# A stage of dense tiles merged with a graph layer, its three engines' operations put in a new order and written out round by round

**Profiler page.** How to read it: one execution, slowest core, us unless ns; L and a number is a source line. 1 busy time by engine, 2 the same in 40 slices (tenths; PEclk the granted TensorE clock), 3 DMA queues, 4 the chain that set the end, 5 groups by cost and what they waited for, 6 DMA issues and landing times.

```text
span 4615.4 us, 43836 instructions
## 1 busy us (share of the span) xinstructions
PE 2615.0 (57%) x7625; PEld 1185.4 (26%) x7625; DVE 2632.8 (57%) x4035; ACT 2250.2 (49%) x4035; POOL 2509.5 (54%) x2386
## 2 busy tenths in 40 slices
PE   0334444545522222220177877787778778699997
PEld 0223222112211111110033333333333333233332
DVE  7677775332346655640065556565555655488785
ACT  0245553222223222220077776776677767476674
POOL 7778864777767777757622212221221221477773
PEclk9866665555555555555599999999999999799998
DMA  5245443222222121122222222222222121455541
GB/s 70 78 148 177 172 148 101 63 66 59 61 44 51 36 50 36 46 53 51 53 55 63 56 61 58 56 62 60 61 53 64 53 68 43 112 149 150 149 147 56
DMA packets 360126, 362.71 MB, mean 79 GB/s; under 512 B 229255, under 2 KB 246368, under 8 KB 359902
## 3 DMA queue, kind: packets, MB, share of 16 engines
q1 hardware_dynamic: 265610, 289.02, 20.6%
q0 software_dynamic: 75584, 72.08, 7.5%
q10 hardware_dynamic: 18836, 0.60, 0.3%
HBM read 261.57 MB, written 107.16 MB: 80 GB/s over the span
## 4 chain that ended last, share of the span: by engine, by line
PE 40%; DVE 18%; issue 14%; POOL 13%; ACT 10%; DMA 3%; ACTq 1%; DVEq 1%; SPq 0%; POOLq 0%
PE ps L1762 29%; PE ps L2011 6%; POOL T L920 5%; POOL gat L911 3%; ACT ksign L2141 3%; POOL eca L911 3%; DVE sc L1094 3%; PE ps L1780 3%; DVE ksign L1082 2%; DVE d1s L1109 1%; DVE d1o L1091 1%; DVE d1s L1138 1%; ACT pk L2141 1%; DVE lists L1082 1%; PE ps L1961 1%
## 5 line engine op out<-in xcount | busy, mean ns | idle before, releaser
L911 POOL DMA_INDIRECT gat<-T,idx x596 | 598.7, 1005 | 1267.8 <-PE ps L1961 1065.9
L1786 PE MATMUL ps<-mats,ksign 64*128 64x64 f32 (+1 forms) x540 | 85.9, 305 | 734.2 <-DVE ksign L1082 734.2
L1082 DVE TENSOR_TENSOR ksign<-ps,ksign 128x512 f32<-128x512 f32 (+1 forms) x208 | 141.9, 689 | 609.5 <-ACT ksign L2141 608.4
L1762 PE MATMUL ps<-ksign,mats 128*128 128x512 f32 (+1 forms) x636 | 390.6, 724 | 152.5 <-DVE ksign L1091 99.3
L911 POOL DMA_INDIRECT sc<-in_x,idxo x288 | 325.0, 1129 | 90.1 <-issue 85.4
L1780 PE MATMUL ps<-mats,pk 128*128 128x128 f32 x536 | 120.4, 389 | 445.0 <-DVE pk L1082 242.4
L2141 ACT ACTIVATE ksign<-ps 128x512 f32<-128x512 f32 (+1 forms) x276 | 164.4, 596 | 352.6 <-PE ps L1762 287.6
L920 POOL DMA_INDIRECT out<-ot,idx x196 | 210.7, 1075 | 125.0 <-issue 57.6
L1786 PEld LDWEIGHTS ps<-mats,ksign 64*128 64x128 f32 (+1 forms) x540 | 63.4, 185 | 819.5 <-issue 615.3
L915 POOL DMA_INDIRECT d1x<-X,idx x196 | 236.8, 1208 | 67.0 <-issue 55.5
L911 POOL DMA_INDIRECT eca<-M,idx x196 | 188.9, 964 | 126.3 <-issue 66.4
(11 more groups left out here) (463 smaller groups left out, 7382.9 us busy)
## 6 DMA issues: line engine op xcount, KB each, us to landing
mk<-MK SPq DMA_DIRECT2D x102, 256.0 KB, 3.4
T<-d1o SPq DMA_DIRECT2D x32, 805.7 KB
dn<-T SPq DMA_DIRECT2D x100, 257.8 KB
d1x<-in_x SPq DMA_DIRECT2D x32, 781.2 KB
out<-sc SPq DMA_DIRECT2D x100, 250.0 KB
M<-dn SPq DMA_DIRECT2D x51, 266.0 KB, 10.1
mk<-RW SPq DMA_DIRECT2D x50, 256.0 KB, 3.9
sc<-EAT SPq DMA_DIRECT2D x25, 512.0 KB
```

Of the source, the lines that this page charges most:

```text
L911: pool.indirect_dma_start(out=dest, out_offset=None, in_=table, in_offset=bass.IndirectOffsetOnAxis(ap=index, axis=0)).then_inc(done, 16)
L1082: dve.tensor_tensor(out_, a, b, op).then_inc(done, 1)
L1762: m = pe.matmul(dest, lhsT, rhs, start=(k == 0), stop=(k == len(parts) - 1))
L1786: m = pe.transpose(dest[:, rows * t:rows * (t + 1)], a[0:rows, blk[t]], ident[0:rows, 0:rows])
```

**Starting point.**

| what | before |
|---|---|
| median of 3 runs | 4617.93 us |
| the profiled execution's own time | 4617.23 us |
| its span in the profile | 4615.4 us |
| TensorE busy (matmul) | 2615.0 us, 57% |
| VectorE busy | 2632.8 us, 57% |
| ScalarE busy | 2250.2 us, 49% |
| GpSimd busy | 2509.5 us, 54% |
| first and last load of a dense tile | 2271.9 and 3860.6 us |
| mean granted TensorE clock | 0.762 |

**Reference program.**

```python
def _layernorm(x, axis=-1, eps=1e-05):
    m = jnp.mean(x, axis=axis, keepdims=True)
    v = jnp.var(x, axis=axis, keepdims=True)
    return (x - m) / jnp.sqrt(v + eps)
...
def _L2_gnn_ref(features, W, b, src, dst):
    ...
        msg = (features * norm_out[:, None])[src]
        agg = jax.ops.segment_sum(msg, dst, num_segments=n_nodes)
        return agg * norm_in[:, None]
    ...
    conv_h = features - agg
    h = conv_h @ W.T + b
    return jax.nn.relu(h)

def _L3_gnn_ref(...):
    ...
    out = jnp.concatenate([m, out], axis=-1) @ Wpost + bpost
    gi = out @ Wih + bih
    gh = x @ Whh + bhh
    ...
    r = jax.nn.sigmoid(ir + hr)
    z = jax.nn.sigmoid(iz + hz)
    n = jnp.tanh(i_n + r * h_n)
    return (1.0 - z) * n + z * x
x = _layernorm(x + _L0_gnn_ref(...))
x = _layernorm(x + _L1_gnn_ref(...))
x = _layernorm(x + _L2_gnn_ref(x, L2_gnn_W, L2_gnn_b, src, dst), axis=-1)
x = _layernorm(x + _L3_gnn_ref(...), axis=-1)
```

**Change tried.** The bookkeeping of the order goes from `Steps` (a repeated list, values computed from the round) to `Plan` (each step of each round gets a constant value). Each operation becomes a function of one tile, and a `tail` lists them tile by tile on each engine, in an order taken from a search on a model; operations of the next round's tiles 0 and 1 stand in the list of this round. The rounds are no longer a loop: they are written out, from -1 to 24. The increments of counting semaphores behind the waits on TensorE and SyncE in this stage fall away. The loads of dense tiles on SyncE are ordered tile by tile too. Operations, their sizes, the tiles and PSUM banks and the number of gathers stay. Where the old order implied a wait or put it early, the new one states it at its user: `dense_c3` and no longer the transposition into the other bank waits for the copy to `do`, `l2_z` waits for the previous `relu`, and `unx` for `zg`.

```diff
-        L2 = Pass("l2", ("z", "norm", "center", "var", "h", "out"),
-                  ("pack", "z", "nout", "sq", "ln", "rstd", "relu", "out"),
-                  ("fsel", "srcf", "x2", "msg", "agg", "aggn", "y3"), ("mk", "gat"), L2W)
+        l2_mk = par_sems("s_l2_mk", L2W)
+        l2_gat = par_sems("s_l2_gat", L2W)
+        L2_pe = Plan(sem("s_l2_pe"), DROUNDS, [
+            (("norm", 1), 0), (("z", 1), 0), (("norm", 0), 0), (("z", 0), 0), (("center", 0), 0), (("center", 1), 0),
+            (("var", 0), 0), (("var", 1), 0), (("h", 1), 0), (("h", 0), 0), (("out", 1), 0), (("out", 0), 0)])
+        L2_act = Plan(sem("s_l2_act"), DROUNDS, [
+            (("pack", 0), 0), (("pack", 1), 0), (("nout", 1), 0), (("z", 0), 0), (("z", 1), 0), (("nout", 0), 0),
+            (("sq", 0), 0), (("sq", 1), 0), (("ln", 0), 0), (("rstd", 0), 0), (("ln", 1), 0), (("rstd", 1), 0),
+            (("relu", 0), 0), (("relu", 1), 0), (("out", 1), 0), (("out", 0), 0)])
+        L2_dve = Plan(sem("s_l2_dve"), DROUNDS, [
...
-        def paired(*names):
-            return [(name, g) for pair in (PAIR_A, PAIR_B) for name in names for g in pair]
-
-        R_act = Steps(sem("s_dn_ract"), paired("square", "ln", "rstd"))
-        R_dve = Steps(sem("s_dn_rdve"), paired("sum", "mean", "centered", "sumsq", "norm"))
+        R_act = Plan(sem("s_dn_ract"), DROUNDS, [
+            (("square", 3), 0), (("square", 2), 0), (("ln", 3), 0), (("rstd", 3), 0), (("ln", 2), 0), (("rstd", 2), 0),
+            (("square", 1), 1), (("square", 0), 1), (("ln", 0), 1), (("ln", 1), 1), (("rstd", 0), 1), (("rstd", 1), 1)])
+        R_dve = Plan(sem("s_dn_rdve"), DROUNDS, [
+            (("sum", 3), 0), (("mean", 3), 0), (("centered", 3), 0), (("sum", 2), 0), (("mean", 2), 0),
+            (("centered", 2), 0), (("sumsq", 3), 0), (("sum", 0), 1), (("sumsq", 2), 0), (("norm", 3), 0),
+            (("norm", 2), 0), (("sum", 1), 1), (("mean", 0), 1), (("centered", 0), 1), (("mean", 1), 1),
+            (("centered", 1), 1), (("sumsq", 0), 1), (("sumsq", 1), 1), (("norm", 0), 1), (("norm", 1), 1)])
...
-        D_pe = Steps(sem("s_dn_pe"), paired("z", "h", "c3", "v3", "gr", "gz", "gh", "gi", "c4", "v4", "out"))
-        D_act = Steps(sem("s_dn_act"), paired("z", "relu", "sq3", "ln3", "r3", "r", "zg", "n",
-                                              "sq4", "ln4", "r4", "out"))
-        D_dve = Steps(sem("s_dn_dve"), paired("y3", "x3", "q", "a", "nx", "unx", "y4", "x4"))
+        D_pe = Plan(sem("s_dn_pe"), DROUNDS, [
+            (("z", 0), 0), (("z", 1), 0), (("h", 0), 0), (("h", 1), 0), (("c3", 0), 0), (("c3", 1), 0), (("v3", 0), 0),
+            (("v3", 1), 0), (("gz", 0), 0), (("gr", 0), 0), (("gr", 1), 0), (("gz", 1), 0), (("gh", 0), 0),
...
-            def tail(i, more=True):
-                if more:
-                    dense_in(i + 1, PAIR_A)
-                dense_out(i, PAIR_A)
-                if more:
-                    dense_in(i + 1, PAIR_B)
-                    l2_in(i + 1)
-                dense_out(i, PAIR_B)
+            for g in DG:
+                dense_in(0, g)
+            l2_in(0)
+            dense_in(1, 0)
+            dense_in(1, 1)
+            for i in range(DROUNDS):
+                dense_in(i + 1, 3)
+                dense_in(i + 1, 2)
+                dense_out(i, 1)
+                dense_out(i, 0)
+                dense_in(i + 2, 0)
+                l2_in(i + 1)
+                dense_in(i + 2, 1)
                 l2_out(i)
-            dense_in(0, PAIR_A)
-            dense_in(0, PAIR_B)
-            l2_in(0)
-            over_rounds(sp, tail, DROUNDS - 1)
-            tail(DROUNDS - 1, more=False)
+                dense_out(i, 2)
+                dense_out(i, 3)
...
-            def dense_gates(i, pair):
-                for b, k, name in ((0, 0, "gr"), (1, 1, "gz"), (0, 3, "gh"), (1, 2, "gi")):
-                    for g in pair:
-                        hold_after(D_dve, i, "x3", g)
-                        if name in ("gh", "gi"):
-                            hold_after(D_act, i, ("r", "zg")[b], g)
-                        product(dps[g][b][:, :], [(dg[:, k, :], wd[g][6][:, :])], D_pe.done(name))
...
+            def dense_gr(i, g):
+                if step(i):
+                    wait(D_dve, "x3", g, i)
+                    product(dps[g][0][:, :], [(dg[:, 0, :], wd[g][6][:, :])], D_pe.done(("gr", g), i))
+
+            def dense_gz(i, g):
+                if step(i):
+                    wait(D_dve, "x3", g, i)
+                    product(dps[g][1][:, :], [(dg[:, 1, :], wd[g][6][:, :])], D_pe.done(("gz", g), i))
+
+            def dense_gh(i, g):
+                if step(i):
+                    wait(D_act, "r", g, i)
+                    product(dps[g][0][:, :], [(dg[:, 3, :], wd[g][6][:, :])], D_pe.done(("gh", g), i))
...
+            def l2_z(i, g):
+                if step(i):
+                    wait(L2_act, "pack", g, i)
+                    wait(L2_act, "relu", g, i - 1)
+                    turn(ps[g][0], [pk2[g][:, t, :] for t in range(4)], L2_pe.done(("z", g), i))
+
...
             def tail(i):
-                dense_rows_in(i, PAIR_A)
-                dense_layer2(i, PAIR_A)
-                l2_rows_in(i)
-                dense_gates(i, PAIR_A)
-                l2_centre(i)
-                l2_var(i)
-                dense_norm(i, PAIR_A)
-                dense_rows_out(i, PAIR_A)
-                dense_rows_in(i, PAIR_B)
-                dense_layer2(i, PAIR_B)
-                dense_gates(i, PAIR_B)
-                l2_h(i)
-                dense_norm(i, PAIR_B)
-                l2_rows_out(i)
-                dense_rows_out(i, PAIR_B)
+                dense_z(i, 0)
+                dense_z(i, 1)
+                dense_h(i, 0)
+                dense_h(i, 1)
+                l2_norm(i, 1)
+                dense_c3(i, 0)
+                dense_c3(i, 1)
+                dense_v3(i, 0)
+                l2_z(i, 1)
+                dense_v3(i, 1)
+                l2_norm(i, 0)
+                dense_gz(i, 0)
+                dense_gr(i, 0)
+                l2_z(i, 0)
+                dense_gr(i, 1)
+                dense_gz(i, 1)
+                dense_gh(i, 0)
+                dense_gh(i, 1)
+                dense_gi(i, 0)
+                dense_gi(i, 1)
+                l2_center(i, 0)
+                l2_center(i, 1)
+                dense_c4(i, 0)
+                l2_var(i, 0)
+                dense_c4(i, 1)
+                dense_v4(i, 0)
+                dense_v4(i, 1)
+                dense_out(i, 0)
+                l2_var(i, 1)
+                dense_out(i, 1)
+                dense_z(i, 2)
+                dense_z(i, 3)
+                dense_h(i, 2)
+                dense_h(i, 3)
...
-            over_rounds(pe, tail, DROUNDS - 1)
-            tail(DROUNDS - 1)
+            for i in range(-1, DROUNDS):
+                tail(i)
...
-            def dense_layer2(i, pair):
-                for g in pair:
-                    after_act(D_pe, i, "z", g)
-                    after_turn_before(D_dve, i, "x4", g)
-                    after_turn_before(D_pe, i, "out", g)
-                    run(D_act.done("z"), wd[g][3][:, :], dps[g][0][:, :], ACT.Copy)
-                for g in pair:
-                    after_act(D_pe, i, "h", g)
-                    run(D_act.done("relu"), wd[g][4][:, :], dps[g][0][:, :], ACT.Relu, bias=b2_col[:, :])
...
+            def dense_z(i, g):
+                if step(i):
+                    wait(D_pe, "z", g, i)
+                    wait_turn(D_dve, "x4", g, i)
+                    wait_turn(D_pe, "out", g, i)
+                    run(D_act.done(("z", g), i), wd[g][3][:, :], dps[g][0][:, :], ACT.Copy)
+
+            def dense_relu(i, g):
+                if step(i):
+                    wait(D_pe, "h", g, i)
+                    run(D_act.done(("relu", g), i), wd[g][4][:, :], dps[g][0][:, :], ACT.Relu, bias=b2_col[:, :])
...
-            def tail(i, more=True):
-                l2_pack(i)
-                dense_layer2(i, PAIR_A)
-                dense_gates(i, PAIR_A)
-                l2_rows_in(i)
-                dense_new(i, PAIR_A)
-                rows_square(i, PAIR_B)
-                l2_square(i)
-                dense_norm(i, PAIR_A)
-                l2_rstd(i)
-                rows_rstd(i, PAIR_B)
-                dense_rows_out(i, PAIR_A)
-                dense_layer2(i, PAIR_B)
-                dense_gates(i, PAIR_B)
-                dense_new(i, PAIR_B)
-                if more:
-                    rows_square(i + 1, PAIR_A)
-                l2_relu(i)
-                dense_norm(i, PAIR_B)
-                if more:
-                    rows_rstd(i + 1, PAIR_A)
-                l2_rows_out(i)
-                dense_rows_out(i, PAIR_B)
...
+            def tail(i):
+                dense_z(i, 0)
+                dense_z(i, 1)
+                dense_relu(i, 0)
+                dense_relu(i, 1)
+                l2_pack(i, 0)
+                dense_sq3(i, 0)
```

(310 more changed lines are left out.)

424 lines of the change are left out of this document (170 added, 254 removed), and 17 rows, old and new, of tables (D_act, D_dve, D_pe).

**Forecast.** It took TensorE as busiest but not full, with 14 us of a 66.7 us round as gaps behind one dependent chain. Saving 6.5 us in each of 25 rounds, 162 us from 4615, gave 4455 us, range 4370 to 4560.

**After the run.** The kernel now needs 5.2% less time.

The median goes from 4616.96 to 4377.73 us (4376.81 to 4378.25, four runs each), a ratio of 0.9481 with a 95% interval of 0.9464 to 0.9497: 239 us less. The profiled executions have spans of 4615.4 and 4375.0 us.

A forecast was written before the change was run, and what follows sets the result against it.

The forecast's parts named there:

- one dependent chain: In a round of the changed stage, TensorE waits for a single chain of dependent steps; gaps of 14 us a round.
- The 72: Operations counted as tile loads in 1200 us of the stage, taken as 18 rounds of 66.7 us each.
- the gaps that it named: TensorE's waits in a round: 3.0 us behind ScalarE's table load, 2.2 and 2.15 around a tile's way out and in.
- The mis-sized term: Saving in the stage's rounds: half to two thirds of 11 us, taken as 6.5 us a round, 25 rounds, 162 us.
- ceiling: Later stage, already written out and ordered this way, TensorE busy 238 of 250 us; reaching that would make rounds 56 us.
- the chain through the shared banks: Tiles two apart share PSUM banks, so two dense chains stand end to end in a round: near 50 us.
- that sum: The 162 us saved over the stage's rounds, said to include fewer gaps keeping the clock up; no separate size.
- Constants in the waits, no increments: Waits in the stage's rounds against constants, without counting increments, make each hop somewhat shorter; no size of its own.
- The rival: Search order rests on wrong durations, one late operation holds all tiles: 2 us more a round, 4670 us; slower 0.09.

The follow-up runs named there:

- two undone parts: Changed kernel with ScalarE's copies of tiles 0 and 1 out ahead, TensorE waiting for them, and layer 2's squares behind the table load, both undone at once: 4545.4 us.

**Why the prediction was right.**

The prediction was 4455 us (4370 to 4560), faster with a chance of 0.85; measured were 4377.7 us, near the lower end of the range. Its direction and the shorter gaps held; its size was a third too small, 163 us against 239, as it gave the clock no term of its own.

**Main cause.** The new order shortens the waits of TensorE in the merged stage, and with the shorter gaps goes a higher granted clock, 0.99 of full speed over the stage instead of 0.92. Of the stage's 234.5 us, 160.1 are gaps and 74.4 are faster matmuls. With the new order in the old loop, with its register waits and increments, the kernel took 4429.7 us, 186 of the 239 us. With the old order and the rounds only written out, it took 4576.5 us, 39 less than before. Between the two kernels that are written out without increments the order makes 282 us (4659.7 against 4377.7). The larger of the two parts of the order that were undone is that ScalarE does layer 2's square ahead of the table load and TensorE no longer has layer 2's variance products ahead of the dense tiles' centering: with that part alone undone the changed kernel took 4515.8 us, 138 more.

**What bounds the stage.** The prediction took TensorE as the busiest engine, with 14 us of gaps in a round of 66.7, behind one dependent chain. (The 72 that it counted for the round are the first sums of dense tiles, one for each tile, and not loads; the round comes out the same.) Right in the main: the stage's time without a matmul fell by 160.1 us, 6.4 a round, and the gaps that it named (3.0 behind ScalarE's table load, 2.2 and 2.15 at a tile's way out and in) became 1.21, 1.25 and none. The gap of 3.0 us wasn't that one chain alone: TensorE stood at layer 2's variance product, and the dense tiles' centering behind it in the list ran 3.7 us after its operand was ready.

**The mis-sized term.** It set the written-out stage behind this one as a ceiling, 56 us a round, and took half to two thirds of that 11 us, since ScalarE has 47 us of work in a round and the chain through the shared banks was put near 50 (its own steps, twice two dozen of 0.6 to 1 us, give 29 to 48). The changed kernel got 9.5 us: a round takes 57.1, and ScalarE's 47 us fit into it, at 82% busy instead of 71%. The gaps alone gave 6.4 us a round, which is the whole of the 6.5 predicted. The clock was to be in that sum, and the ceiling kept TensorE's 53 us of matmuls a round as they were at 0.92; they became 49.9 at 1.00 (2400 to 3600 us), and that came on top with 3.0 us a round over the stage. How near the chain is to a floor no run shows: TensorE still has 7.2 us of gaps a round, and 147 of 152 us of them between 2400 and 3600 us end with operands of the dense tiles. The clock can even be the larger part here: with layer 2's square put back behind the table load, 82.2 us of the 141.1 us by which the profiled execution grew were slower matmuls and 58.9 were gaps.

**Constants in the waits, no increments.** The prediction had each hop somewhat shorter by them. Partly so, and not as a saving that stands by itself. In the old order, writing the rounds out left the time without a matmul as it was (1997.8 against 2000.4 us) and its 39 us came from a better clock, 0.95. Dropping the increments then shortened the gaps by 39.9 us but the clock fell to 0.87 and the matmuls took 129.1 us more: 4659.7 us, slower than before. Only with the new order, whose clock is 1.00 in the steady rounds either way, do loop, register waits and increments together show their own cost, 52 us or 2.1 a round, all of it time without a matmul. The prediction had no price for the clock falling through this, and was saved from it by the order.

**The rival.** One operation that comes late by the model and holds all tiles was given 4670 us. It didn't appear in the changed kernel: between 2400 and 3600 us no gap of TensorE is longer than 1.4 us. What such a misplacement costs is shown by the changed kernel with layer 2's squares put back behind the table load and its variance products ahead of the centering: 138 us.

What stays open: why the old order has the higher clock with the increments, as the gaps are nearly the same with and without them (2.11 and 2.02 us at the place compared), and whether TensorE's or SyncE's do it. The length of a single gap doesn't settle it, as the clock held behind 3.07 us in one kernel and fell behind 1.34 and 0.32 in another. And 114 us of the order's gain, what two undone parts leave over against the old order in the same writing, weren't given to single steps.

**What to carry to other kernels.**

Where two chains of work share engines that run in order, look in each engine's list for an operation of the slack chain that stands ahead of the tight one, above all behind a ScalarE table load, and move it behind what the tight chain needs next; putting one such place back cost 138 us here, of the 239 gained. Count a gap of TensorE with the slow matmuls behind it: hold the busy time of the same matmuls in two traces against each other, which gives the clock's share of a gain in one subtraction. And judge loop overhead and order together, since what shortens the gaps a little can still cost the clock: the same dropping of increments went with the slowest kernel here and with the fastest.

**What the hardware showed unexpectedly.**

- Fewer instructions made the kernel slower. Written out in the old order, with increments of a counting semaphore behind the waits of TensorE and SyncE 4576.5 us, without 4659.7; TensorE's granted clock in the steady rounds was 0.95 and 0.87, and the time without a matmul shrank by 39.9 us meanwhile.
- The clock fell to its lower level behind gaps of 1.6 to 3.0 us in some kernels (after 2.98 us, two products at 1.81 and 1.70 us instead of 0.86), and held in others behind gaps as long: in the old order, written out and with increments, two products came at 0.93 and 0.86 us right behind a gap of 3.07 us, and at 0.94 and 0.86 us behind one of 2.11.
- It can fall behind shorter ones too: in the changed kernel, at 2840.85 us, behind gaps of 1.34 and 0.32 us, two products took 3.48 us to the next start, at a granted clock of 0.50 between 2842 and 2844 us. This is rare there, as the clock of 2400 to 3600 us is 1.00.
- A table load of ScalarE held up the next activation by 1.29 us from its start in both orders, nothing more.
